# Order of loads and first projections at the start of a fused attention and routed-expert kernel

**Trace summary.** The page is one execution under the profiler, slowest core; times in us unless marked ns, Lnnn a source line. Parts: engine busy times, 40 slices in busy tenths (PEclk is TensorE's granted clock), DMA queues, the critical chain, the costliest instruction groups (busy, mean ns, idle before and its releaser), DMA issues.

```text
span 225.6 us, 4528 instructions
## 1 busy us (share of the span) xinstructions
PE 187.6 (83%) x1068; PEld 157.1 (70%) x1068; DVE 154.2 (68%) x647; ACT 125.2 (56%) x353; POOL 102.2 (45%) x133
## 2 busy tenths in 40 slices
PE   6589999999998999999999589986986699993000
PEld 2467888888896888899898589775865478882000
DVE  0457666688889889789887885999885527776000
ACT  2016657457673775865786444455643447887200
POOL 6001331222354324765717143436677635777760
PEclk9999999999999999999999957999697969999555
DMA  4961449500630501613301172115666675732210
GB/s 123 353 224 48 142 129 349 174 0 3 247 128 3 186 0 46 242 55 97 135 1 51 54 199 84 51 49 168 180 195 249 190 214 147 220 122 74 87 42 0
DMA packets 21225, 28.56 MB, mean 127 GB/s; under 512 B 3117, under 2 KB 16942, under 8 KB 21072
## 3 DMA queue, kind: packets, MB, share of 16 engines
q1 hardware_dynamic: 17168, 19.34, 27.3%
q0 software_dynamic: 3456, 8.66, 10.5%
q10 hardware_dynamic: 576, 0.26, 0.6%
HBM read 18.52 MB, written 10.65 MB: 129 GB/s over the span
## 4 chain that ended last, share of the span: by engine, by line
PE 59%; DVE 11%; issue 8%; DMA 6%; SPq 5%; POOL 4%; ACT 3%; DVEq 1%; POOLq 1%; ACTq 0%
PE bank L990 20%; PE bank L1006 13%; PE pair_banks L1040 6%; POOL out L504 4%; PE bank L1117 4%; PE bank L1065 4%; DMA xT_sb<-in_xT 3%; PE bank L1030 3%; PE bank L1050 3%; PE pair_banks L1117 2%; PE bank L1017 2%; SPq L415 2%; DVE ctxn L717 2%; DMA xs<-routed_rows 1%; SPq L416 1%
## 5 line engine op out<-in xcount | busy, mean ns | idle before, releaser
L990 PE MATMUL bank<-wkq,xTs 128*128 128x512 f32 (+1 forms) x198 | 52.3, 400 | 2.5 <-DVE wkq L643 1.5
L504 POOL DMA_INDIRECT out<-o_sb,xs_id x39 | 37.9, 972 | 22.6 <-ACT o_sb L599 15.2
L495 POOL DMA_INDIRECT routed_rows<-x,row_of x32 | 32.6, 1020 | 20.7 <-DVE row_of L779 12.6
L488 POOL TENSOR_TENSOR esum<-esum,ekn 128x256 f32<-128x256 f32 x24 | 20.1, 837 | 48.2 <-ACT ekn L539 48.2
L1117 PE MATMUL bank<-w_sb,xsT 128*128 x128 | 37.2, 418 | 4.7 <-DVE yc L868 2.7
L990 PEld LDWEIGHTS bank<-wkq,xTs 128*128 128x128 f32 x198 | 34.1, 189 | 8.8 <-DVE wkq L643 1.9
L567 ACT ACTIVATE ek<-neg_s,neg_max 128x256 f32<-128x256 f32 x32 | 16.3, 509 | 41.5 <-DVE neg_max L679 41.5
L1006 PE MATMUL bank<-ekn,x_sb 128*128 128x256 f32 x128 | 32.6, 380 | 0.5 <-ACT ekn L539 0.3
L1117 PEld LDWEIGHTS bank<-w_sb,xsT 128*128 128x128 f32 x128 | 23.9, 208 | 8.9 <-issue 6.7
L1006 PEld LDWEIGHTS bank<-ekn,x_sb 128*128 128x128 f32 x128 | 23.8, 189 | 5.4 <-issue 1.2
L1040 PE MATMUL pair_banks<-kvd,eT_sb 128*128 128x136 f32 x128 | 21.6, 294 | 3.7 <-DVE ctxn L717 2.8
(11 more groups left out here) (124 smaller groups left out, 318.9 us busy)
## 6 DMA issues: line engine op xcount, KB each, us to landing
xs<-routed_rows SPq DMA_DIRECT2D x39, 132.0 KB, 2.3
xT_sb<-in_xT SPq DMA_DIRECT2D x8, 512.0 KB, 4.5
x_sb<-in_x SPq DMA_DIRECT2D x8, 512.0 KB, 5.0
w_sb<-in_W SPq DMA_DIRECT2D x2, 1024.0 KB, 9.1
routed_rows<-filler SPq DMA_DIRECT2D x8, 132.0 KB
bias_sb<-in_b SPq DMA_DIRECT2D x1, 1024.0 KB, 7.1
out<-o_sb,xs_id POOLq DMA_INDIRECT x39, 2.5
routed_rows<-x,row_of POOLq DMA_INDIRECT x32, 2.6
```

The costliest lines, as they stand in the source:

```text
L488: pool.tensor_tensor(esum[:, b % 2, :], first_in, ekn[:, t % E_RING, :], ALU.add).then_inc(esum_ready, 1)
L495: pool.indirect_dma_start(out=rows, out_offset=bass.IndirectOffsetOnAxis(ap=row_of[:, t:t + 1], axis=0), in_=x1[:, t, :], in_offset=None, ...
L504: pool.indirect_dma_start(out=out, out_offset=bass.IndirectOffsetOnAxis(ap=xs_id[:, n:n + 1], axis=0), in_=o_sb[:, n % Y_RING, :], in_offs ...
L990: last = pe.matmul(proj_ps[t % 2][:, part, :], xTs[:, t % XT_RING, xi, c, :], wkq[:, wi, c, part, :], start=(xi + wi + c == 0), stop=((xi, ...
```

**Old kernel.**

| | before |
|---|---|
| time, median of 3 runs | 227.49 us (225.86 to 230.69) |
| the profiled execution's own time | 227.29 us |
| its span in the profile | 225.6 us |
| PE (TensorE) busy | 187.6 us, 83% |
| DVE (VectorE) busy | 154.2 us, 68% |
| ACT (ScalarE) busy | 125.2 us, 56% |
| POOL (GpSimd) busy | 102.2 us, 45% |
| mean granted TensorE clock | 0.926 |

**Computes.**

```python
x = hidden_states                                        # (4, 1024, 256)
q = softmax((x @ Wq.T + bq) @ Wfq.T + bfq, axis=-1)
k = softmax((x @ Wk.T + bk) @ Wfk.T + bfk, axis=-1)
v = x @ Wv.T + bv
scores = einsum('bhsd,bhtd->bhst', q, k)                 # 16 heads
ctx = (scores / scores.sum(-1)) @ v
x = layernorm(x + ctx)
idx = argmax(x @ sign(tile_sigs).T)                      # one of 8 experts
out = layernorm(x + x @ W[idx] + b[idx])
```

**Change tried.** Four things are altered, all ahead of the slot loop. WfkT and WfqT are loaded by ScalarE's DMA queue and not by SyncE's; the first token tile of xT has a load of its own ahead of Wq, and the other three of its chunk come after Wq. ScalarE copies the high part of each fold from PSUM. The keys of tiles 0 and 1 are projected before the fold of Wq, and their queries after it, each by itself. Tile 2 is split ahead of the loop too. `projected` and `compared` give the semaphore counts for the new order.

```diff
+        def projected(t, i):
+            return 1 + t + 2 * i if t < 2 else t + 3
+
+        def compared(t, i):
+            return 1 + t + 2 * i if t < 2 else 2 * t + i + 1
...
         def _(sp):
-            def load_xT(c):
+            def load_xT(c, skipped=0):
                 if c >= 2:
                     sp.wait_ge(xTs_ready, CHUNK * (c - 1))
-                sp.dma_start(xT_sb[:, c % 2, :, :], halves(xT[:, c * CHUNK * P:(c + 1) * CHUNK * P])
+                sp.dma_start(xT_sb[:, c % 2, :, skipped:], halves(xT[:, c * CHUNK * P + skipped:(c + 1) * CHUNK * P])
                              ).then_inc(xT_loaded[c % 2], 16)
...
             sp.dma_start(w_raw[:, 0], halves(Wk)).then_inc(wk_loaded, 16)
-            sp.dma_start(w_raw[:, 1], halves(WfkT)).then_inc(wk_loaded, 16)
-            load_xT(0)
+            sp.dma_start(xT_sb[:, 0, :, 0:P], halves(xT[:, 0:P])).then_inc(xT_first, 16)
             sp.dma_start(w_raw[:, 2], halves(Wq)).then_inc(wq_loaded, 16)
-            sp.dma_start(w_raw[:, 3], halves(WfqT)).then_inc(wq_loaded, 16)
+            load_xT(0, P)
             load_x(0)
...
         def _(act):
+            act.dma_start(w_raw[:, 1], halves(WfkT)).then_inc(wk_loaded, 16)
             act.dma_start(b_col[:, 0], bk).then_inc(wk_loaded, 16)
             act.dma_start(bf_row[:, 0], in_all(bfk)).then_inc(wk_loaded, 16)
+            act.dma_start(w_raw[:, 3], halves(WfqT)).then_inc(wq_loaded, 16)
...
+            def save_fold_high(i):
+                act.wait_ge(fold_ready, 2 * i + 1)
+                act.copy(wkq[:, 0, :, i, :], fold_ps.rearrange("p (c f) -> p c f", c=2)).then_inc(fold_high, 1)
+
             act.wait_ge(consts_v, 7)
+            save_fold_high(0)
+            key_exponents(0)
+            save_fold_high(1)
...
             def save_fold(i, row):
-                dve.wait_ge(fold_ready, 2 * i + 1)
-                dve.tensor_copy(wc[:, 0], fold).then_inc(fold_high, 1)
                 dve.wait_ge(fold_high, i + 1)
...
             widen(0, wk_loaded)
             split(0)
             save_fold(0, bk_row)
+            split(1)
             dve.wait_ge(fold_saved, 2)
             maximum(0, 0)
             widen(1, wq_loaded)
-            split(1)
+            maximum(1, 0)
+            split(2)
             save_fold(1, bq_row)
             dve.wait_ge(fold_saved, 4)
...
             fold(0, wk_loaded)
             pe.wait_ge(fold_saved, 1)
             project(0, 0)
+            project(1, 0)
             pe.wait_ge(fold_saved, 2)
             fold(1, wq_loaded)
             pe.wait_ge(fold_saved, 4)
             pe.wait_ge(neg_ready, 1)
             project(0, 1)
+            pe.wait_ge(neg_ready, 2)
+            project(1, 1)
             pe.wait_ge(consts_v, 7)
             for S in range(SLOTS):
                 for t in fronts.get(S, ()):
-                    if t:
+                    if t >= 2:
                         project(t, slice(0, 2))
```

More of the change, by code:

```diff
@@ L281, in build @@
         b_widened, fold_ready, fold_high, fold_saved = sem("b_widened"), sem("fold_ready"), sem("fold_high"), sem("fold_saved")
-        xT_loaded, x_loaded = sems("xT_loaded", 2), sems("x_loaded", X_RING // CHUNK)
+        xT_first, xT_loaded, x_loaded = sem("xT_first"), sems("xT_loaded", 2), sems("x_loaded", X_RING // CHUNK)
         xTs_high, xTs_ready = sem("xTs_high"), sem("xTs_ready")
@@ L344, in expert_columns @@
             return bass.ds(((word >> (bits * i)) & (X - 1)) * E, E)
-        def projected(t):
-            return t + 2 if t else 1
+        def projected(t, i):
+            return 1 + t + 2 * i if t < 2 else t + 3
+        def compared(t, i):
+            return 1 + t + 2 * i if t < 2 else 2 * t + i + 1
         splits = at(front_slot, NT, -3)
@@ L565, in key_exponents @@
             def key_exponents(t):
-                act.wait_ge(neg_ready, 2 * t + 1)
+                act.wait_ge(neg_ready, compared(t, 0))
                 act.activation(ek[:, t % 2, :], neg_s[:, t % 3, 0, :], ACT.Exp, scale=-1.0,
@@ L570, in query_exponents @@
             def query_exponents(t):
-                act.wait_ge(neg_ready, 2 * t + 2)
+                act.wait_ge(neg_ready, compared(t, 1))
                 if t >= E_RING:
@@ L617, in _ @@
                 for t in fronts.get(S, ()):
-                    key_exponents(t)
+                    if t:
+                        key_exponents(t)
                     query_exponents(t)
@@ L664, in split @@
                 part = xT_sb[:, t // CHUNK % 2, :, t % CHUNK * P:(t % CHUNK + 1) * P]
-                if t % CHUNK == 0:
+                if t == 0:
+                    dve.wait_ge(xT_first, 16)
+                elif t % CHUNK == 0 or t == 1:
                     dve.wait_ge(xT_loaded[t // CHUNK % 2], 16 * (t // CHUNK // 2 + 1))
                 if t >= XT_RING:
-                    dve.wait_ge(proj_ready, t - XT_RING + 2)
+                    dve.wait_ge(proj_ready, t - XT_RING + 3)
                 dve.tensor_copy(xTs[:, t % XT_RING, 0], part).then_inc(xTs_high, 1)
@@ L675, in maximum @@
             def maximum(t, i):
-                dve.wait_ge(proj_ready, projected(t) + (1 if i and not t else 0))
+                dve.wait_ge(proj_ready, projected(t, i))
                 if t >= 3:
@@ L918, in _ @@
                 for t in splits.get(S, ()):
-                    if t >= 2:
+                    if t >= 3:
                         split(t)
@@ L984, in project @@
                 if t >= 2:
-                    pe.wait_ge(neg_ready, 2 * (t - 2) + 2)
+                    pe.wait_ge(neg_ready, compared(t - 2, 1))
                 for xi, wi in ((0, 0), (0, 1), (1, 0)):
```

**Predicted.** The prediction took one chain of loads, splits, folds and projections to bound the first 18 us, then TensorE (83% busy). Its terms were summed as 0.6 us sooner to 0.4 us later, giving 227.0 us, range 225.0 to 228.8.

**Effect.** New time over old: 1.0092, so slower.

| | before | changed |
|---|---|---|
| time, median of 20 runs each | 228.58 us (225.86 to 231.45) | 232.18 us (228.04 to 233.78) |
| ratio of changed to before | | 1.0092, 95% interval 1.005 to 1.0133 |
| profiled execution's own time | 227.29 us | 229.88 us |
| its span in the profile | 225.6 us | 228.2 us |
| PE busy | 187.6 us, 83% | 187.6 us, 82% |

The change made the kernel slower by about 0.9%, 2.1 us. The ratio leaves out runs more than 1.5% above the fastest of their kernel, so it is smaller than the ratio of the two medians.

The account below looks back on a forecast made before the run.

Parts of the forecast that it names:

- likeliest 0.4 us sooner: Whole kernel: the likeliest value of the forecast's sum, within 0.6 us sooner to 0.4 us later.
- that copy should start near 8.5 us: Key fold before the loop: high part's copy, now on ScalarE, starts near 8.5 us instead of 9.70 us.
- It needs the rest of the xT chunk: Before the query fold: project(1, 0) needs the rest of xT, waiting behind Wq, estimated in at 10.1 to 10.8 us.
- The query fold starts at 11.8 to 12.5 us: Fold of the query weights: starts after rest of xT, split 0.78 us and projection 0.98 us; it began at 12.06 us before.
- 0.6 us sooner: Whole kernel: the favourable end of the forecast's sum; the other end is 0.4 us later.
- Behind it the chain has the same length: From query fold to first key product: length unchanged, since that product waits for ekn, ending at 18.11 us, not the projection.
- The strongest way to slower: Start: ten loads on two queues starve each other, xT's rest near 13 us, query fold 2.5 us later, about 230 us.

**Why the prediction was wrong.**

The main cause of the measured loss is the wait of the first fold (the product of the two key weights, TensorE's first real work) for its loads, together with TensorE's clock after it. The changed order of loads let the last of the fold's four loads land at 8.0 and 7.6 us in two profiles, against 6.6 and 5.9 us in two profiles of the kernel before. TensorE, its warm-up of nine matmuls over at about 5 us, sat idle for 3.0 and 2.7 us, against 1.8 and 1.1 us before, and then ran the first fold wholly or mostly at 1.2 GHz, 3.78 and 3.35 us against 1.99 us in both profiles before. With each fold made to wait for its two weights alone, and nothing else altered in the changed kernel, the first key product came at 17.40 us instead of 21.80 us, and the kernel took 226.54 us, 0.9888 of the kernel before (0.9773 to 1.0004, four runs), where the changed kernel takes 1.0092 and, timed again, 1.0149.

The prediction was 227.0 us, 225.0 to 228.8, "likeliest 0.4 us sooner"; the changed kernel took 232.18 us by its median and 1.0092 of the kernel before (1.005 to 1.0133), 2.1 us more. Part of the distance to 227.0 us is the base: the kernel before has a median of 228.58 us over 20 runs, where the forecast stood on 227.49 us from three.

- **The step that failed: "that copy should start near 8.5 us".** This is the start of the copy that saves the first fold's high part. The prediction took the end of the first fold's products, 8.68 us, from the trace of before and carried it over, as if the fold's own start stood still or moved ahead. The fold waits for four loads on one semaphore; before, the last to land was the weight WfkT. The change put the keys' bias row third instead of second on ScalarE's queue, behind WfkT, and gave the first token tile and Wq a place ahead of it or beside it on the other queue, and now the bias row was last. The fold started at 8.06 us instead of 6.69, and the copy at 11.94 us. The prediction asked when xT and WfqT land and never asked which load completes the fold's set.
- **The clock was not in the sum at all.** The fold's products took 1.79 us longer than in the first profile before. Not all of it is owed to the change: in that profile of the changed kernel the clock had not risen by the end of the warm-up, which the change leaves alone, while in its second profile and with the loads alone changed it had risen and fell again, in the wait or half a microsecond behind it. With 22 warm-up matmuls instead of 9, the fold started at 8.60 us, took 1.74 us, and the first key product came 1.94 us sooner; the kernel then ran at 0.997 of the kernel before (0.9927 to 1.0012). The Trainium skill, "TensorE: Matmul & The Clock Gate", section "What's actually happening", says that the throttled state is the default and that activity releases it. The trace agrees: where the loads alone were changed, the granted clock fell to 0.50 in the idle stretch ahead of the fold and was at 1.00 again for the second fold.
- **"It needs the rest of the xT chunk": the size was near, and it did not bind.** The second projection of keys, now ahead of the query fold, needs the other three token tiles of the chunk. The estimate for their landing was 10.1 to 10.8 us; it was 9.7 us. It bound only when the bias row was put ahead of the first token tile: then they landed at 12.0 us, TensorE stood 2.3 us for tile 1's split, and the kernel took 1.013 of the kernel before (1.0041 to 1.0218).
- **"The query fold starts at 11.8 to 12.5 us": missed, 15.70 and 14.45 us**, by what came ahead of it, and not in the main by the order of work. With the loads of before and the new order of work the first fold started at 5.99 us, the query fold, behind a slow first fold, at 13.17 us, and the kernel took 226.82 us, 0.9853 of the kernel before (0.9759 to 0.9948). The forecast's own sum is loose at this place as well: 11.8 to 12.5 us against 12.06 us is 0.3 us sooner to 0.4 us later, so neither "0.6 us sooner" nor "likeliest 0.4 us sooner" comes out of its terms.
- **"Behind it the chain has the same length": held.** From the query fold to the first key product it was 6.10 us against 6.20, and the key product did wait for `ekn`, the scaled exponents of the keys.
- **The strongest way to slower** had the right kind, loads that delay each other, and about the right time, 230 us, but the wrong load: it watched the rest of xT, which landed on time. That its time is near is luck.

The loads changed alone give 21.05 us for the first key product and 1.0052 of the kernel before (1.0005 to 1.01). The bias row's place behind WfkT is not what makes it late: with the bias row put ahead of WfkT on the same queue, WfkT landed last, at 7.65 us, and the kernel took 1.0157 (1.0082 to 1.0232). With the bias row moved to SyncE's queue, so that all four of the set were issued ahead of the token tile and Wq, they were in at 6.1 us. That fits a set held up by the bytes ahead of it and beside it; it fits as well a set of which ScalarE's queue carried too large a share, and no run tells the two apart. The Trainium skill, "DMA: Bandwidth & Descriptors", section "Issuing engines are not separate DMA queues", says that loads of either queue run on the same 16 DMA engines and interleave. The trace agrees: from 5 to 7 us of the changed kernel ScalarE's queue took 55.5% and SyncE's 37.2% of the time of the same 16 engines.

Open: how much of the loss, over many executions, is wait and how much is clock, since the clock of one fold differed between executions of one kernel. What follows the first key product varied between 205 and 209 us over the ten profiles of this study, without regard to what was changed at the front, so single spans do not rank kernels that are 1 us apart. Nor do the ratios follow the front closely: 19.28 us at the first key product went with 0.9853, 19.95 us with 1.013 and 21.05 us with 1.0052. Three of these comparisons rest on four runs each, and the kernels with the bias waits moved, the longer warm-up, the old loads or the new loads alone were timed on another chip than the changed kernel's repeat, so the size of each part of the loss is not shown, only its place.

**What to carry to other kernels.**

When loads are moved, list for each wait every load that counts on its semaphore, and reckon when the last one lands, the small ones included. A matmul should not wait for data that it does not read: semaphores of their own for the biases were worth 4.4 us at the first key product, from one profile to another. And a wait ahead of TensorE can be priced twice, by its length and by the clock at which the next matmuls run. Two profiles of one kernel can differ by a fast or slow start of TensorE alone, so take a second one before a difference is put down to a change.

**What the runs showed of the hardware.**

- The granted clock can be shown as 1.00 through a stretch whose matmuls run at half rate: in the changed kernel's first profile the fold took 3.78 us under 1.00, and with the loads alone changed the same fold took the same 3.78 us under 0.50. The ten traces hold no clock record ahead of the first rise, which came between 3.75 and 13.88 us, and what lies ahead of it is shown as 1.00. There durations are the better witness.
- Nine warm-up matmuls do not make sure of the clock. The same nine took from 3.42 to 4.02 us; at 4.02 us all of them ran at the slow rate. With the idle time of TensorE behind them and the first fold's eight matmuls:

| kernel | warm-up, us | idle, us | first fold, us |
|---|---|---|---|
| before, first profile | 3.78 | 1.84 | 1.99 |
| before, second profile | 3.79 | 1.14 | 1.99 |
| bias row second on SyncE's queue, behind Wk | 3.65 | 1.41 | 2.00 |
| loads alone changed | 3.42 | 3.97 | 3.78 |
| changed, second profile | 3.92 | 2.69 | 3.35 |
| order of work alone changed | 4.02 | 0.89 | 3.77 |
| fold waits for its weights alone | 4.02 | none | 2.78 |
| bias row ahead of WfkT | 4.02 | 2.59 | 3.78 |
| changed, first profile | 4.02 | 2.96 | 3.78 |

  Where the clock had risen in the warm-up, the fold was fast after up to 1.84 us of idle and slow after 2.69 us and more. Where it had not risen, the fold was slow after any wait, and partly slow without one.
- The second fold of the kernel before took 1.74 us in one execution, where TensorE had been idle for 1.53 us ahead of the projection before it, and 3.25 us in another, where that had been 1.81 us.
- The 16 DMA engines were nearly fully busy at a low rate for a while in the changed kernel. From 5 to 7 us they were busy for 93% of the time (55.5% for ScalarE's queue, 37.2% for SyncE's) at 180 GB/s, where each microsecond from 8 to 13 us gave 354 to 405 GB/s. ScalarE's queue used its share on 123 packets and 0.11 MB:

```profile
q10 hardware_dynamic: 123, 0.11, 55.5%
q1 hardware_dynamic: 203, 0.25, 37.2%
```

  That is 144 ns for a packet (0.555 x 16 x 2.0 us / 123) against 59 ns on the other queue. The loads in flight there were the bias row, one row of 1 KB read into 128 partitions, and WfqT behind it, issued at 2.35 us. That such a broadcast is what costs was not isolated.
